# Two hardware loops of an attention kernel written out as straight-line programs, with every wait on a constant

## The chip, the cores and the metric

The kernel runs on one core of a Trainium2 chip. The metric is the device time of one launch in microseconds (us), taken as the median of three runs. The core has five instruction streams that run side by side and meet only at semaphores: TensorE (PE in the profile, its weight loads PEld), VectorE (DVE), ScalarE (ACT), GpSimd (POOL) and SyncE (SP). SP does no arithmetic here: it issues every transfer, including the transposes that the transfer engines (DMA) make.

## The reference, cut to what matters

```
h   = relu(layernorm(x))                          # x is 4096 x 512
q   = h @ Wq.T + bq ; k = key @ Wk.T + bk ; v = value @ Wv.T + bv
s   = (q @ k.T) / sqrt(4096) * adj                # adj is 4096 x 4096, zeros and ones
s   = where(abs(s) < 1e-5, -1e9, s)
out = x + (softmax(s) @ v) @ Wm.T + bm
```

One head of attention over 4096 rows of width 512, masked by an adjacency matrix, with a normalisation ahead of it and a residual behind it.

## The kernel before, in words

All wide products are made of float16 matrix multiplications. Each float32 operand is split into a high and a low float16 half, and a product is the sum of three of the four half products (`THREE`), so that 4 slices of the inner dimension make 12 instructions into one bank of PSUM.

The program has three stages after a short set-up of weights.

- **Value stage** (about 57 to 148 us). Eight groups of 512 rows of `value` go through split, transpose, multiplication (line 615), and bn_stats of `x` runs beside it.
- **Query stage** (about 148 to 290 us). Eight groups of 512 rows of `h` are split, transposed and multiplied (line 646), and the result goes through ACT (line 780), DVE (line 1054) and POOL (line 515) into a scratch in memory. Beside it `v` is split in two halves: ACT makes the high half (line 804), DVE the low one (line 1071). Keys are split by ACT (line 797) and DVE (line 1065) and transposed by SP (line 415) in every second group.
- **Main stage** (about 270 us to the end). 32 blocks of 128 query rows. Block `b` has 8 chunks `c` of 512 keys. Per chunk PE makes 12 instructions for the scores of block `b` (line 666), and behind them 12 for the product of probabilities and `v` of an earlier block (line 686). That second product lags by 11 chunks (`VLAG`), so that it is chunk `c - 3` of block `b - 1` where `c` is 3 or more. ACT takes a chunk of scores out of PSUM (line 826); DVE multiplies by the mask (line 1088); ACT makes the absolute value (line 849); DVE turns it into a penalty (line 1106) and adds it with a row maximum (line 1109). A block later ACT takes the exponential (line 833), and ACT and DVE split the probabilities into halves (lines 843 and 1096), 1024 columns at a time.

The probabilities then have to be transposed: SP issues four transposes per block, here called T0 to T3 (line 495). T1 holds the operand of the product at `c = 5`. What matters for the order on SP's queue is that it is one queue, and each instruction waits in its place. Per block `b` it holds: load of `q` for `b + 1` (line 398); T0; store of the finished rows of block `b - 2` (line 471), which waits for the semaphore `s_fin`; T1; half a mask load (line 402); T2; load of `x` rows (line 480); T3; the other half of the mask.

`s_fin` comes from DVE. In `finish` DVE makes a reciprocal (line 1124), scales it (line 1126) and writes the finished rows (line 1131). `finish` stands in DVE's program behind the work on chunk 3, thus behind its row maximum (line 1109). So T1 of a block waits, through the store in front of it, for DVE's chunk 3, although T1's own operands are ready earlier.

Each stage is run by a helper. `group_phase` runs groups -2, -1, 0 as written-out code, groups 1 to 4 in a hardware loop of two turns with two groups each, and 5 to 7 as written-out code. `main_phase` runs blocks 0 to 3 as written-out code, blocks 4 to 29 in a hardware loop of 13 turns with two blocks each (an even one, then an odd one), and 30 to 33 as written-out code. Every engine has its own loop with its own counter. In a loop the group or block number is a register, so addresses and the numbers that semaphores are compared with are worked out in registers; in written-out code they are constants. The functions `group` and `block` are the same for both.

Of the kernel before, what the change touches and what calls it, by code (L numbers as in the profile page):

```python
# [5 lines left out]
def adjacency_attention(  # L6
# [34 lines left out]
    NT = N // P  # L41
# [3 lines left out]
    NS = NT // CT  # L45
# [13 lines left out]
    with ctx:  # L59
# [207 lines left out]
        def group_phase(eng, group):  # L267

            for s in (-2, -1, 0):
                group(s, s % 2)  # L270
            with eng.Fori(1, NS - 4, 2) as s:
                group(s, 1)
                group(s + 1, 0)
            for s in (NS - 3, NS - 2, NS - 1):
                group(s, s % 2)
# [36 lines left out]
        def main_phase(eng, block):  # L312

            for b in range(4):
                block(b, b % 2)
            with eng.Fori(4, NT - 3, 2) as b:
                block(b, 0)
                block(b + 1, 1)
            for b in range(NT - 2, NT + 2):
                block(b, b % 2)  # L320
# [21 lines left out]
        def _(sp):  # L342
# [16 lines left out]
            def group(s, par):  # L359
# [23 lines left out]
                for half in range(2):  # L383
                    if inside(s, NS, 1) and not early(s, -1):
# [8 lines left out]
                        ).then_inc(s_vT[half], 16)  # L393

            group_phase(sp, group)

            def load_q(b, par):
# [21 lines left out]
            def group(s, par):  # L419
# [28 lines left out]
                if inside(s, NS):  # L448
                    for f in range(DT):
# [5 lines left out]
                        if key_at(s, par, f):  # L455
                            transpose_key(*key_at(s, par, f))

            group_phase(sp, group)
            store_q(NS - 1, 1)
            for half in range(2):  # L460
# [25 lines left out]
            def transpose(b, j):  # L486
# [5 lines left out]
                if not (early(b, 1) and j < 2):  # L492
# [3 lines left out]
                                       ).then_inc(s_pT[j % 2], 16)  # L496

            main_phase(sp, block)
            for par in range(2):
                sp.wait_ge(s_out[par], 16 * (NT // 2))  # L500
# [3 lines left out]
        def _(gp):  # L504
# [6 lines left out]
            def group(s, par):  # L511
                for f in range(DT):
# [6 lines left out]
                    if inside(s, NS, 2) and 0 <= half < 2:  # L519
# [3 lines left out]
                        else:  # L523
# [4 lines left out]
                                                ALU.mult, ALU.mult).then_inc(s_hhi, 1)  # L528

            group_phase(gp, group)  # L530

            def block(b, par):
                if isinstance(b, int) and b >= NT:
# [3 lines left out]
                                        ALU.add).then_inc(s_xb, 1)  # L537

            main_phase(gp, block)


        @block_.tensor
        def _(pe):
# [109 lines left out]
            def block(b, par):  # L653
                for c in range(NC):
# [16 lines left out]
                    if at:  # L671
# [16 lines left out]
                        last.then_inc(s_pv, 1)  # L688

            main_phase(pe, block)  # L690


# [469 lines left out]
```

## Time and profile before

| | before |
|---|---|
| three runs, us | 1627.67, 1629.97, 1630.98 (median 1629.97) |
| profiled execution, first to last instruction, us | 1626.7 |
| PE busy | 1560.1 us (96%), 7060 instructions |
| DVE busy | 864.5 us (53%) |
| ACT busy | 746.2 us (46%) |
| POOL busy | 124.3 us (8%) |
| instruction fetch packets | 18 in queue 8, 15 in queue 14 |

The page lists the time of the profiled execution as its span alone; the three runs are other executions, timed from outside. PE is busy nine tenths or more of nearly every slice from 100 us on, apart from the query stage, and its granted clock is 1.00 of full speed in the main stage. A busy share near one means that only single short waits of PE are left to find, which the shares of the page cannot show; they are in the waits and the timeline of one block.

### The profile page before, as it was taken

To read this page: it belongs to the slowest core of one execution; us is meant where nothing else is said; L and a number is where in the kernel's file an instruction comes from. 1 tells how busy PE (TensorE), PEld (TensorE's weight loads), DVE (VectorE), ACT (ScalarE), POOL (GpSimd) and SP (SyncE) were. 2 spreads that over 40 slices of the span, in tenths; PEclk is the share of its full clock that TensorE was granted. 3 is DMA by queue.
4 is the path that set the end of the run, shared out by engine and by line. 5 is a ranking of instruction groups with operands and counts; after the bars stand their busy time and mean duration, and the time that the engine had idled before them with its cause. 6 is when DMAs were issued, how large, how long until landed. Compare 5 with 4: busy or idle time off the path is not lost.

```text
span 1626.7 us, 20292 instructions
## 1 busy us (share of the span) xinstructions
PE 1560.1 (96%) x7060; PEld 699.9 (43%) x7060; DVE 864.5 (53%) x1654; ACT 746.2 (46%) x972; POOL 124.3 (8%) x87
## 2 busy tenths in 40 slices
PE   8898878899999999999999999999999999999998
PEld 4343323344444444444444444444444444444443
DVE  2786987654444545444545454445444444444442
ACT  2576456644444444444444444444444444444442
POOL 0001664000000000000000000000000000000000
PEclk9999999999999999999999999999999999999999
DMA  9998989644444444444444444444444444444544
GB/s 340 248 280 210 235 213 230 183 121 112 113 117 114 116 122 122 122 122 122 122 122 122 122 118 117 119 122 121 113 109 118 115 117 119 122 122 122 123 91 78
DMA packets 416435, 231.15 MB, mean 142 GB/s; under 512 B 370065, under 2 KB 378257, under 8 KB 407954
## 3 DMA queue, kind: packets, MB, share of 16 engines
q1 hardware_dynamic: 416402, 230.73, 56.3%
q8 instruction: 18, 0.29, 0.1%
q14 instruction: 15, 0.12, 0.0%
HBM read 121.64 MB, written 16.78 MB: 85 GB/s over the span
## 4 chain that ended last, share of the span: by engine, by line
PE 68%; DMA 10%; DVE 9%; ACT 4%; SPq 4%; issue 3%; POOL 1%; DVEq 0%; POOLq 0%; ACTq 0%
PE bank L686 32%; PE bank L666 30%; DMA arena<-arena 8%; PE bank L615 3%; DVE arena L1096 2%; SPq L415 2%; ACT arena L843 2%; ACT arena L826 1%; DVE arena L1131 1%; DVE arena L1109 1%; PE bank L557 1%; SPq L390 1%; DMA q_scratch<-arena 1%; DVE arena L1021 1%; SPq L471 1%
## 5 line engine op out<-in xcount | busy, mean ns | idle before, releaser
L686 PE MATMUL bank<-v_sb,arena 128*128 128x512 f16 x3072 | 705.5, 380 | 14.4 <-DMA arena<-arena 13.1
L666 PE MATMUL bank<-key_sb,arena 128*128 128x512 f16 x3072 | 705.0, 380 | 10.6 <-DMA arena<-q_scratch 8.1
L826 ACT ACTIVATE arena<-bank,c_cur,inv_qk 128x512 f32<-128x512 f32 x256 | 198.3, 775 | 585.7 <-PE bank L666 584.9
L686 PEld LDWEIGHTS bank<-v_sb,arena 128*128 128x128 f16 x3072 | 298.3, 98 | 386.2 <-DMA arena<-arena 30.6
L666 PEld LDWEIGHTS bank<-key_sb,arena 128*128 128x128 f16 x3072 | 300.7, 98 | 375.1 <-DMA arena<-q_scratch 9.1
L1088 DVE TENSOR_TENSOR arena<-arena 128x512 f32<-128x512 f32 x256 | 178.0, 695 | 375.3 <-ACT arena L826 373.8
L1096 DVE SCALAR_TENSOR_TENSOR arena<-arena 128x1024 f16<-128x1024 f32 x128 | 156.8, 1226 | 160.7 <-ACT arena L843 160.7
L849 ACT ACTIVATE arena<-arena 128x512 f32<-128x512 f32 x256 | 159.4, 623 | 136.4 <-DVE arena L1088 136.4
L1109 DVE CUSTOM_DVE_ANT_0 arena<-arena 128x512 f32<-128x512 f32 x256 | 183.6, 717 | 37.2 <-DVE arena L1106 0.5
L1106 DVE TENSOR_SCALAR arena<-arena 128x512 f32<-128x512 f32 x256 | 109.5, 428 | 87.1 <-ACT arena L849 87.1
L536 POOL TENSOR_TENSOR arena<-arena,out_bias 128x512 f32<-128x512 f32 x32 | 48.3, 1509 | 1261.7 <-DMA arena<-in_x_dram 1261.7
L843 ACT ACTIVATE arena<-arena 128x1024 f16<-128x1024 f32 x128 | 134.1, 1048 | 10.9 <-DMA arena<-arena 7.5
L833 ACT ACTIVATE arena<-arena,neg_max 128x4096 f32<-128x4096 f32 x32 | 118.3, 3697 | 2.2 <-DVE neg_max L1118 2.2
L646 PE MATMUL bank<-arena 128*128 128x512 f16 x384 | 92.6, 405 | 23.2 <-DMA arena<-arena 13.9
L615 PE MATMUL bank<-arena 128*128 128x512 f16 x384 | 85.3, 385 | 2.5 <-DMA arena<-arena 2.5
L646 PEld LDWEIGHTS bank<-arena 128*128 128x128 f16 x384 | 38.7, 103 | 76.7 <-issue 31.9
L615 PEld LDWEIGHTS bank<-arena 128*128 128x128 f16 x384 | 37.6, 99 | 49.5 <-DMA arena<-arena 3.8
L515 POOL TENSOR_TENSOR arena<-arena 128x512 f16<-128x512 f32 x32 | 53.5, 1674 | 56.4 <-DVE arena L1054 56.4
L804 ACT ACTIVATE v_sb<-v_sb,sc 128x512 f16<-128x512 f32 (+1 forms) x32 | 22.9, 717 | 45.4 <-DVE v_sb L1071 45.4
L1071 DVE SCALAR_TENSOR_TENSOR v_sb<-v_sb,sc 128x512 f16<-128x512 f32 (+1 forms) x32 | 37.3, 1167 | 7.5 <-ACT v_sb L804 7.5
L1131 DVE SCALAR_TENSOR_TENSOR arena<-bank,rden,arena 128x512 f32<-128x512 f32 x32 | 24.0, 751 | 19.0 <-PE bank L686 15.7
L526 POOL TENSOR_SCALAR arena<-arena 128x1024 f16<-128x1024 f32 x16 | 21.7, 1354 | 143.8 <-ACT arena L721 139.1
(125 smaller groups left out, 454.6 us busy)
## 6 DMA issues: line engine op xcount, KB each, us to landing
arena<-in_adj_dram SPq DMA_DIRECT2D x64, 1024.0 KB, 5.7
key_sb<-in_L_gnn_key_dram SPq DMA_DIRECT2D x2, 4096.0 KB, 19.8
arena<-in_L_gnn_value_dram SPq DMA_DIRECT2D x8, 1024.0 KB, 5.8
arena<-in_x_dram SPq DMA_DIRECT2D x16, 512.0 KB, 7.0
arena<-in_x_dram SPq DMA_DIRECT2D x8, 1024.0 KB, 6.1
q_scratch<-arena SPq DMA_DIRECT2D x16, 512.0 KB, 3.6
arena<-q_scratch SPq DMA_DIRECT2D x32, 256.0 KB, 5.1
arena<-in_x_dram SPq DMA_DIRECT2D x32, 256.0 KB, 3.3
```

The source lines that it names most:

```text
L615: last = nc.tensor.matmul(bank[4 + r][:, :], rowT[par][:, r, hv, d, :], c_pair[:, d, hc, :], start=(i == 0), stop=(i == 3 * DT - 1))
L646: last = nc.tensor.matmul(bank[4 + f][:, :], a_pair[:, e, ha, f * P:(f + 1) * P], rowT[par][:, :, hh, e, :], start=(i == 0), stop=(i == 3 ...
L666: last = nc.tensor.matmul(bank[c % 4][:, :], qT[:, par, f, hq, :], k16[:, c * CT:(c + 1) * CT, hk, f, :], start=(i == 0), stop=(i == 3 * D ...
L686: last = nc.tensor.matmul(o[:, :], pT[j % 2][:, hp, vc % 2 * CT + k, :], v16[:, m, hv, :], start=(m == 0 and i == 0), stop=(m == NT - 1 an ...
L826: nc.scalar.activation(probs[par][:, c * 512:(c + 1) * 512], bank[c % 4][:, :], ACT.Identity, scale=inv_qk[:, 0:1], bias=c_cur[:, par:par ...
L833: nc.scalar.activation(probs[1 - par], probs[1 - par], ACT.Exp, bias=neg_max[:, 1 - par:2 - par], scale=1.0, accum_out=den[:, 1 - par:2 - ...
L843: nc.scalar.activation(p_pair[j % 2][:, 0:1024], probs[1 - par][:, j * 1024:(j + 1) * 1024], ACT.Copy, scale=PSCALE).then_inc(s_phi, 1)
L849: nc.scalar.activation(adj_half[c // 4][:, (c % 4) * 512:(c % 4 + 1) * 512], probs[par][:, c * 512:(c + 1) * 512], ACT.Abs).then_inc(s_abs, 1)
L1088: nc.vector.tensor_tensor(chunk, chunk, small, ALU.mult).then_inc(s_times, 1)
L1096: nc.vector.scalar_tensor_tensor(p_pair[j % 2][:, 1024:2048], probs[1 - par][:, j * 1024:(j + 1) * 1024], PSCALE, p_pair[j % 2][:, 0:1024] ...
L1106: nc.vector.tensor_scalar(small, small, LIMIT, MASKED, ALU.is_lt, ALU.mult).then_inc(s_mask, 1)
L1109: nc.vector.tensor_tensor_reduce(out=chunk, in0=chunk, in1=small, scale=1.0, scalar=-3.0e38, op0=ALU.add, op1=ALU.max, accum_out=chunk_max ...
```

## The change

In both helpers the hardware loop becomes a loop of the Python that writes the program. The same groups and blocks follow each other in the same order on every engine, with constants for all addresses and for all numbers that a semaphore is compared with. The instructions that advance a counter, work out a register and branch are gone. Where a wait on a register had to stand as an instruction of its own, the constant stands on the instruction that waits.

```
@@ -268,7 +268,7 @@
             for s in (-2, -1, 0):
                 group(s, s % 2)
-            with eng.Fori(1, NS - 4, 2) as s:
+            for s in range(1, NS - 4, 2):
                 group(s, 1)
                 group(s + 1, 0)
             for s in (NS - 3, NS - 2, NS - 1):
@@ -313,7 +313,7 @@
             for b in range(4):
                 block(b, b % 2)
-            with eng.Fori(4, NT - 3, 2) as b:
+            for b in range(4, NT - 3, 2):
                 block(b, 0)
                 block(b + 1, 1)
             for b in range(NT - 2, NT + 2):
```

The program gets longer: matrix instructions as written stand 2194 times on PE before (a loop body counted once) and 6994 times now; on DVE all instructions go from 846 to 2069, on ACT from 527 to 1141, on SP from 341 to 715, on POOL from 85 to 102.

DVE's program of an even block of the loop (block 4), at `finish`, before:

```order
L1124 RECIPROCAL rden<-den 128x1 [waits s_exp]
L1126 TENSOR_SCALAR rden<-rden,inv_pv 128x1 [waits s_rd]
L1129 REGISTER_ALU [waits s_rden]
L1131 SCALAR_TENSOR_TENSOR arena<-bank,rden,arena 128x512 [waits s_xb,s_pv]
L1087 REGISTER_ALU [waits s_adj1]
L1088 TENSOR_TENSOR arena<-arena 128x512 [waits s_score]
```

and the same place of the same block now:

```order
L1124 RECIPROCAL rden<-den 128x1 [waits s_exp]
L1126 TENSOR_SCALAR rden<-rden,inv_pv 128x1 [waits s_rd]
L1131 SCALAR_TENSOR_TENSOR arena<-bank,rden,arena 128x512 [waits s_xb,s_pv,s_rden]
L1088 TENSOR_TENSOR arena<-arena 128x512 [waits s_score,s_adj1]
L1091 COPY c_cur<-c_all 128x1
```

Between the scaled reciprocal and the finished rows stood a register instruction that held the wait for `s_rden`; it is gone, and the wait is with the others. In the odd block of a turn that register instruction stood nowhere, since the register was already worked out.

SP's queue of a block of the loop (block 4), from the load of `q` to T1, before:

```order
L398 ISA [waits s_qk]
L398 DMA arena<-q_scratch 128x1024
L490 ISA
L493 ISA [waits s_plo]
L495 DMA_TRANSPOSE arena<-arena 128x16x128 [waits s_pv]
L471 ISA [waits s_fin]
L471 DMA out_dram<-arena 128x512
L490 REGISTER_ALU
L495 DMA_TRANSPOSE arena<-arena 128x16x128 [waits s_plo,s_pv]
```

and now, to the mask load behind T1:

```order
L398 DMA arena<-q_scratch 128x1024 [waits s_qk]
L495 DMA_TRANSPOSE arena<-arena 128x16x128 [waits s_plo,s_pv]
L471 DMA out_dram<-arena 128x512 [waits s_fin]
L495 DMA_TRANSPOSE arena<-arena 128x16x128 [waits s_plo,s_pv]
L402 DMA arena<-in_adj_dram 128x2048 [waits s_masked]
```

The store of finished rows carries its own wait for `s_fin`, where a separate instruction took the wait and set the address, and no register instruction stands between the store and T1. The order of the transfers is the same.

## Rows read from the trace of the kernel before

**Rows 1.** The page's chain that ended last, shares of the span by engine.

```profile
PE 68%; DMA 10%; DVE 9%; ACT 4%; SPq 4%; issue 3%; POOL 1%; DVEq 0%; POOLq 0%; ACTq 0%
```

**Rows 2.** Stretch, its us, busy PE PEld DVE ACT POOL; clock, DMA: blocks 1-3, loop.

```profile
314.50:399.50 85.00, 85.00 (x396) 38.41 (x394) 48.65 (x95) 42.07 (x53) 2.95 (x2) 1.00 0.46 115
526.00:1489.00 963.00, 957.94 (x4422) 430.59 (x4421) 473.30 (x944) 420.82 (x507) 35.72 (x23) 1.00 0.48 119
```

**Rows 3.** Waits in 526 to 1489 us: us in total, times, longest us.

```profile
PEld bank L686 <- DMA arena<-arena: 16.4, 23, 0.9
```

**Rows 4.** Timeline, even loop block 14: start us, us, instruction, idle time before it.

```profile
859.30 0.69 DVE L1109 CUSTOM_DVE_ANT_0 arena<-arena 128x512 f32<-128x512 f32 x1
...
860.53 0.75 DVE L1131 SCALAR_TENSOR_TENSOR arena<-bank,rden,arena 128x512 f32<-128x512 f32 x1 [0.21 <-DVE rden L1126]
...
861.46 0.36 SPq L471 DMA_DIRECT2D out_dram<-arena  x1
...
862.04 2.01 SPq L495 DMA_TRANSPOSE arena<-arena  x1
...
863.41 2.75 PE L666 MATMUL bank<-key_sb,arena 128*128 128x512 f16 x12
...
866.49 2.76 PE L686 MATMUL bank<-v_sb,arena 128*128 128x512 f16 x12 [0.33 <-DMA arena<-arena]
```

**Rows 5.** Timeline, odd loop block 15: the same places.

```profile
901.24 0.69 DVE L1109 CUSTOM_DVE_ANT_0 arena<-arena 128x512 f32<-128x512 f32 x1
...
903.79 2.04 SPq L495 DMA_TRANSPOSE arena<-arena  x1
...
905.35 2.75 PE L666 MATMUL bank<-key_sb,arena 128*128 128x512 f16 x12
...
908.18 2.76 PE L686 MATMUL bank<-v_sb,arena 128*128 128x512 f16 x12
```

**Rows 6.** Timeline, written-out block 30: the same places.

```profile
1528.58 0.69 DVE L1109 CUSTOM_DVE_ANT_0 arena<-arena 128x512 f32<-128x512 f32 x1
...
1529.64 0.75 DVE L1131 SCALAR_TENSOR_TENSOR arena<-bank,rden,arena 128x512 f32<-128x512 f32 x1
...
1530.09 2.75 PE L686 MATMUL bank<-v_sb,arena 128*128 128x512 f16 x12
...
1530.41 0.35 SPq L471 DMA_DIRECT2D out_dram<-arena  x1
...
1530.92 2.15 SPq L495 DMA_TRANSPOSE arena<-arena  x1
...
1532.68 2.75 PE L666 MATMUL bank<-key_sb,arena 128*128 128x512 f16 x12
...
1535.37 2.76 PE L686 MATMUL bank<-v_sb,arena 128*128 128x512 f16 x12
```

**Rows 7.** Instruction queues, 313 to 498 us: packets, MB, share of 16 engines.

```profile
q8 instruction: 7, 0.11, 0.2%
q14 instruction: 4, 0.03, 0.1%
```

**Rows 8.** Transfers by queue, 500 to 1520 us: the only queue listed.

```profile
q1 hardware_dynamic: 221204, 121.87, 48.0%
```

**Rows 9.** Timeline of written-out block 3, and transfers by queue at 404.8 to 405.2.

```profile
400.92 2.08 SPq L495 DMA_TRANSPOSE arena<-arena  x1
...
405.68 0.82 PE L686 MATMUL bank<-v_sb,arena 128*128 128x512 f16 x3 [0.24 <-DMA arena<-arena]
...
q14 instruction: 1, 0.01, 4.8%
```

**Rows 10.** Timeline of the query stage, first group of the loop.

```profile
184.78 1.64 DVE L1071 SCALAR_TENSOR_TENSOR v_sb<-v_sb,sc  x1
...
186.64 0.72 ACT L804 ACTIVATE v_sb<-v_sb,sc  x1 [2.48 <-DVE v_sb L1071]
...
189.43 2.35 DVE L1065 SCALAR_TENSOR_TENSOR arena<-key_sb,sc,arena 128x2048 f16<-128x2048 f16 x1 [0.88 <-ACT arena L797]
```

More of the change, by code:

```diff
@@ L270, in group_phase @@
                 group(s, s % 2)
-            with eng.Fori(1, NS - 4, 2) as s:
+            for s in range(1, NS - 4, 2):
                 group(s, 1)
@@ L315, in main_phase @@
                 block(b, b % 2)
-            with eng.Fori(4, NT - 3, 2) as b:
+            for b in range(4, NT - 3, 2):
                 block(b, 0)
```

## Prediction

> **What bounds the kernel now.** I read the chain of waits first: 68% of the span is PE, 3% "issue" [rows 1]. So anything that does not let PE start a product earlier is worth nothing in the main stage, whatever it saves on DVE, ACT or SP. Then the busy time by stretch, since written-out blocks and loop blocks stand side by side in this one trace. In written-out blocks 1 to 3 PE is busy 85.00 of 85.00 us; in the loop 957.94 of 963.00 us [rows 2]. The granted clock is 1.00 in both (2.4 GHz), so the missing 5 us are waits and not a slower clock. The waits of the loop name one place: weight loads of line 686 wait for a transpose, 23 times in the 23 blocks of the stretch, 16.4 us together [rows 3]. Weight loads run ahead of the products, so PE itself loses less than that.
>
> The timeline of one block shows which transpose. PE starts a group of 12 instructions 2.59 us after the one before (1530.09 to 1532.68) [rows 6]. In even loop block 14 the product at `c = 5` starts at 866.49, its scores at 863.41: 866.49 - 863.41 - 2.59 = 0.49 us late. In odd loop block 15 it is 908.18 - 905.35 - 2.59 = 0.24 us, in written-out block 30 it is 1535.37 - 1532.68 - 2.59 = 0.10 us [rows 4 to 6]. The operand is T1, and T1 is late because SP holds it behind the store that waits for DVE.
>
> **The change part by part.** *Hand-over to T1 (26 blocks).* I take the time from DVE's row maximum of chunk 3 (line 1109) to the issue of T1 on SP: 862.04 - 859.30 = 2.74 us in the even loop block, 903.79 - 901.24 = 2.55 us in the odd one, 1530.92 - 1528.58 = 2.34 us in the written-out one [rows 4 to 6]. Where the 0.40 us of the even block lie can be read from the rows. From line 1109 to line 1131 it is 1.23 us against 1.06: 0.17 us, the register instruction that waits for `s_rden`. From the end of line 1131 to the store it is 861.46 - 861.28 = 0.18 us against 0.02: 0.16 us, the wait that stands alone ahead of the store. From the end of the store to T1 it is 0.22 us against 0.16: 0.06 us, the register instruction ahead of T1. The odd block lacks the first of them, hence 0.21 us. All of them go, and the code becomes that of block 30. The transpose itself does not change: from issue to PE's start it takes 4.45 us in block 14 and 4.45 us in block 30.
>
> What is late next? 0.49 - 0.40 = 0.09 us stay in an even block and 0.24 - 0.21 = 0.03 us in an odd one. T1 is still the last to arrive, just about, so the whole saving counts: 13 x 0.40 + 13 x 0.21 = 7.9 us. T0, T2 and T3 cost nothing in the written-out stretch, where PE shows no gap [rows 2].
>
> *Counters, branches and registers elsewhere in the main stage.* On ACT, POOL and in the rest of DVE's block they cost PE nothing: every other wait of PE is already covered in the loop as it is in written-out code, and what covers it is PE's own 41 us per block (16 x 2.59). I set 0; were the cover gone, the lateness left over in rows 4 and 5 could shrink as well, 13 x 0.09 + 13 x 0.03 = 1.6 us at most. Also 0 for the back edge of PE's own loop, which falls between two groups without a gap in the loop's listed waits.
>
> *Fetching the longer program (26 blocks).* Inside the loop no instruction is fetched at all: from 500 to 1520 us all 221204 packets are in queue 1 [rows 8]. From 313 to 498 us, written-out blocks and the first turn, there are 7 packets in queue 8 and 4 in queue 14 [rows 7], some 2.5 per block, so about 65 more will run through the loop's blocks. The volume is nothing (0.3% of the engines' share). What can cost is a packet that stands in the way of T1's end. One is in the trace: in block 3 a packet of queue 14 goes out at 404.8 to 405.2, when T1 is about to land, and T1 takes 405.68 - 400.92 = 4.76 us instead of 4.45 [rows 9, 6]: 0.31 us late. The lower end is 0, since block 30 with the same code shows no such delay. The rate of the trace (one of the four written-out blocks 2, 3, 30, 31) gives 6.5 blocks and 2.0 us; every block hit would be 26 x 0.31 = 8.1 us. I take 4 blocks, 1.2 us: four blocks are few to take a rate from, and 2.5 short packets in 41 us seldom meet one landing.
>
> The Trainium skill (Runtime: NRT & Kernel Launch, section Instruction fetch mechanics) says that a sequencer streams a long program by itself and that crossing a block of code is mostly hidden. By that this term would be 0 and the sum 1.2 us lower. The trace agrees for most of the written-out blocks and not for block 3, with its 4.76 us.
>
> *Query stage.* The loop has two turns with one odd group each that hands `v` and keys from DVE to ACT and back. DVE ends line 1071 at 184.78 + 1.64 = 186.42 and ACT starts line 804 at 186.64, 0.22 us later [rows 10]; the nearest hand-over on constants is 0.02 us [rows 6]. DVE then waits 0.88 us for ACT before the key split (line 1065) [rows 10], and nothing else is ready, so about 0.2 us per turn come through: 2 x 0.2 = 0.4 us. The ends are 0 (transfers fill the gap) and 2 x 0.88 = 1.8 us (the whole wait). In the value stage PE's products set the pace of the loop's groups, and I set 0; the price without this cover is one hand-over of 0.22 us in each of four groups, 0.9 us.
>
> **The sum.** -7.9 + 1.2 - 0.4 = -7.1 us. The span of the profiled execution goes from 1626.7 to 1619.6 us. The median of the runs stands 3.3 us above that span; I carry this over unchanged: 1629.97 - 7.1 = 1622.9 us.
>
> **The rivals.**
>
> *PE becomes free of gaps.* Lateness vanishes whole: 13 x (0.49 + 0.24) = 9.5 us, no packet costs anything, and 0.4 us in the query stage: 1620.1 us. For it: block 30 keeps only 0.10 us. Against it: that 0.10 us is there, and block 3.
>
> *The saving is taken up again.* T1 is issued earlier, but lands no earlier in many blocks because a fetch packet sits in its way, or the hand-overs in the middle of the program are slower than at its end. With 0.31 us in two thirds of the blocks: 17 x 0.31 = 5.3 us against 8.3 us, 1627.0 us; that is no change within what can be told. For it: the one observed hit, and the end of T1's write is where a wait shows. Against it: blocks 2, 30 and 31. That the loop's registers cost nothing, so that the change does nothing, is spoken against by the three gaps of rows 4 beside rows 6.
>
> *Code fetch takes over, slower.* The long packets are those of queue 8: 0.2% of 16 engines over 185 us is 5.9 us for 7 packets, 0.85 us each [rows 7]. If such a packet stood in front of T1's last write, T1 would be late by up to its length. At 0.85 us in every second block (13 x 0.85 = 11.1 us) the time is 1629.97 - 8.3 + 11.1 = 1632.8 us. It decides from 10 blocks on (8.3 / 0.85), and shows as slower from 14. For it: T1 has no slack left, and there are about 1.5 such packets per block. Against it: none of the seven fell on a T1 in the written-out blocks so visibly, as PE shows no gap in blocks 1 to 3 [rows 2].
>
> The Trainium skill (DMA: Bandwidth & Descriptors, section Queues, rings and completion order) states that each transfer engine takes turns between its queues by whole packets. This bears on the last rival: one fetch packet would hold up one engine's part of a transpose. The 4.76 us of block 3 fit it.
>
> **How the numbers follow.** What three runs of this kernel can tell from no change is about 0.2%, 3.3 us. The forecast of 1622.9 us has 0.70, its own range 1621 to 1625 (fetch between 0 and 2.0 us plus the spread of the runs). PE free of gaps has 0.12, the saving taken up again 0.13, code fetch 0.05. Faster by over 0.2% (below 1626.7): 0.70 + 0.12 + a small part of the third, 0.83. Within: 0.13. Slower by over 0.2%: 0.04. The range of 1619.0 to 1626.8 us takes in the gapless case and the near side of the third.
>
> **What would show it.** If right: from line 1109 of chunk 3 to T1 about 2.34 us in every block, 2.59 us between nearly all groups of PE, weight loads of line 686 waiting some 0.71 - 0.31 = 0.4 us per block instead of 16.4 / 23 = 0.71 [rows 3], and a period of about 41.5 us. Fetch packets now run through the whole main stage, and any block whose T1 takes over 4.6 us should have one at its landing. The forecast is wrong if DVE, ACT or SP shows idle stretches that no semaphore explains (late code), if T1 takes longer in most blocks, or if the query stage moves by more than 2 us either way.

## The result, and the profile after

The changed kernel takes 1624.86 us (median of 16 runs, 1623.77 to 1628.31), the kernel before 1628.68 us in the runs made beside it (16 runs, 1627.33 to 1633.17). The ratio is 0.9973, 95% interval 0.9966 to 0.9981: 4.4 us faster, between 3.1 and 5.5 (the two medians alone differ by 3.8). The forecast was 1622.9 us and a gain of 7.1 us. The direction and the mechanism of the gain came out; the gain is some 3 us smaller than the sum, and the rest of the document is about where these went.

The profiled execution has a span of 1622.7 us and a time of 1624.47 us. Its page first: the two instruction queues, the chain that ended last by engine, and the products of probabilities and `v` (busy us, mean ns, then idle time ahead of them).

```profile
q8 instruction: 55, 0.90, 0.2%
q14 instruction: 32, 0.26, 0.0%
...
PE 82%; DMA 5%; DVE 4%; SPq 3%; issue 3%; ACT 2%; POOL 1%; DVEq 0%; POOLq 0%; ACTq 0%
...
L686 PE MATMUL bank<-v_sb,arena 128*128 128x512 f16 x3072 | 706.2, 380 | 10.5 <-DMA arena<-arena 10.4
```

PE has grown from 68% to 82% of the chain [rows 1], and DMA has fallen from 10% to 5%: most of the links that went through a transpose are gone. There are 87 instruction packets where there were 33, 54 more (the prediction said about 65). Next, busy time by stretch (the columns of [rows 2]) and the waits of the weight loads of line 686 in the second stretch (us in total, times, longest us).

```profile
314.50:399.50 85.00, 84.97 (x388) 38.08 (x387) 47.42 (x92) 42.86 (x55) 3.00 (x2) 0.99 0.49 115
526.00:1489.00 963.00, 961.17 (x4445) 432.94 (x4444) 470.53 (x953) 421.87 (x508) 30.85 (x23) 1.00 0.50 121
```

```profile
PEld bank L686 <- DMA arena<-arena: 11.2, 23, 1.2
```

In the former loop PE is missing 1.8 us of 963 instead of 5.1 [rows 2]. The weight loads still wait 23 times, but 11.2 us instead of 16.4 [rows 3]; the longest wait is 1.2 us where it was 0.9. Fewer gaps, then, and some longer ones. In the first stretch PE is as busy as before but makes 388 instructions instead of 396, at a granted clock of 0.99 instead of 1.00; this comes up again under the early stages. The timeline of block 14 (start, duration, engine, line) shows an ordinary block:

```profile
858.53 0.69 DVE L1109 CUSTOM_DVE_ANT_0 arena<-arena 128x512 f32<-128x512 f32 x1
...
859.59 0.75 DVE L1131 SCALAR_TENSOR_TENSOR arena<-bank,rden,arena 128x512 f32<-128x512 f32 x1
...
860.37 0.34 SPq L471 DMA_DIRECT2D out_dram<-arena  x1
...
860.86 2.08 SPq L495 DMA_TRANSPOSE arena<-arena  x1
...
862.64 2.75 PE L666 MATMUL bank<-key_sb,arena 128*128 128x512 f16 x12
...
865.27 2.76 PE L686 MATMUL bank<-v_sb,arena 128*128 128x512 f16 x12
```

Compare it with [rows 4]. From the row maximum to T1 it is 860.86 - 858.53 = 2.33 us instead of 2.74; T1 to PE's start is 4.41 us; and the product starts 865.27 - 862.64 - 2.59 = 0.04 us late instead of 0.49. Block 10 is another kind:

```profile
691.62 0.69 DVE L1109 CUSTOM_DVE_ANT_0 arena<-arena 128x512 f32<-128x512 f32 x1
...
692.68 0.75 DVE L1131 SCALAR_TENSOR_TENSOR arena<-bank,rden,arena 128x512 f32<-128x512 f32 x1
...
693.46 0.34 SPq L471 DMA_DIRECT2D out_dram<-arena  x1
...
694.29 1.48 SPq L495 DMA_TRANSPOSE arena<-arena  x1
...
695.73 2.75 PE L666 MATMUL bank<-key_sb,arena 128*128 128x512 f16 x12
...
699.23 2.76 PE L686 MATMUL bank<-v_sb,arena 128*128 128x512 f16 x12 [0.74 <-DMA arena<-arena]
```

Between the end of the store (693.80) and T1 there are 0.49 us instead of 0.15, with no semaphore to explain them: SP's own queue stood still for a third of a microsecond. (Idle stretches that no semaphore explains were one of the signs that the prediction had named against itself; they show at two places.) T1 then took 4.94 us to PE's start instead of 4.45. The product is 699.23 - 695.73 - 2.59 = 0.91 us late. Transfers by queue from 695 to 696 us show why this block differs from its neighbours:

```profile
q14 instruction: 1, 0.01, 2.2%
```

A packet of queue 14 goes out at 695.17, 0.88 us after T1's issue. Of the 18 packets of that queue from 500 to 1520 us four fall between T1's issue and its landing, in three blocks: 10, 20 and 25. These are the late blocks of the stretch, with 0.91, 0.58 and 0.81 us; block 30, with a packet at 2.25 us behind T1's issue, is 0.48 us late. Blocks 2 and 18, 0.19 us each, are late without one. All others lie between 0.02 and 0.11 us. In block 25 SP stood still as in block 10.

Added up over blocks 2 to 31, the lateness at `c = 5` is 4.7 us where it was 11.0: 6.3 us gained. From the row maximum of chunk 3 in block 2 to the end of the span it is 1622.7 - 359.40 = 1263.3 us, and before 1626.7 - 357.08 = 1269.6 us: again 6.3 us. But block 2 comes 2.3 us later than it did before, so that 4.0 us are left in the span. That shift and the late blocks were the questions for the runs.

### The profile page after: what moved, and what is told of

It is laid out like the page before. It is cut to its first block, busy times and chain, and to the rows that moved or that the text cites. A ratio compares the mean times of both kernels' runs of the same rounds, so it can differ in the third digit from the quotient of the medians.

```text
span 1622.7 us, 18341 instructions
## 1 busy us (share of the span) xinstructions
PE 1562.0 (96%) x7060; PEld 701.3 (43%) x7060; DVE 861.4 (53%) x1654; ACT 746.8 (46%) x972; POOL 119.4 (7%) x87
## 4 chain that ended last, share of the span: by engine, by line
PE 82%; DMA 5%; DVE 4%; SPq 3%; issue 3%; ACT 2%; POOL 1%; DVEq 0%; POOLq 0%; ACTq 0%
PE bank L686 39%; PE bank L666 38%; PE bank L615 3%; DMA arena<-arena 3%; DMA q_scratch<-arena 1%; PE bank L557 1%; SPq L415 1%; SPq L390 1%; POOL arena L515 1%; DVE v_sb L1071 1%; SPq L429 1%; DMA arena<-in_x_dram 1%; DVE arena L1096 1%; DVE arena L1013 1%; ACT arena L797 0%
## 5 line engine op out<-in xcount | busy, mean ns | idle before, releaser
L686 PE MATMUL bank<-v_sb,arena 128*128 128x512 f16 x3072 | 706.2, 380 | 10.5 <-DMA arena<-arena 10.4
L1109 DVE CUSTOM_DVE_ANT_0 arena<-arena 128x512 f32<-128x512 f32 x256 | 179.2, 700 | 37.1 <-DVE arena L1106 0.5
L536 POOL TENSOR_TENSOR arena<-arena,out_bias 128x512 f32<-128x512 f32 x32 | 43.3, 1354 | 1262.9 <-DMA arena<-in_x_dram 1262.9
L646 PE MATMUL bank<-arena 128*128 128x512 f16 x384 | 94.5, 410 | 20.7 <-DMA arena<-arena 11.2
L804 ACT ACTIVATE v_sb<-v_sb,sc 128x512 f16<-128x512 f32 x32 | 22.9, 717 | 44.3 <-DVE v_sb L1071 44.3
L1071 DVE SCALAR_TENSOR_TENSOR v_sb<-v_sb,sc 128x512 f16<-128x512 f32 x32 | 39.0, 1219 | 5.9 <-ACT v_sb L804 5.9
```

The lines of the kernel that those rows point to most:

```text
L646: last = nc.tensor.matmul(bank[4 + f][:, :], a_pair[:, e, ha, f * P:(f + 1) * P], rowT[par][:, :, hh, e, :], start=(i == 0), stop=(i == 3 ...
L686: last = nc.tensor.matmul(o[:, :], pT[j % 2][:, hp, vc % 2 * CT + k, :], v16[:, m, hv, :], start=(m == 0 and i == 0), stop=(m == NT - 1 an ...
L1109: nc.vector.tensor_tensor_reduce(out=chunk, in0=chunk, in1=small, scale=1.0, scalar=-3.0e38, op0=ALU.add, op1=ALU.max, accum_out=chunk_max ...
```

## Experiments

The theory was that the whole gain is the hand-over to T1, that the late blocks come from queue 14 (the code of DVE, ACT, SP and POOL) because T1 has no slack, and that the 2.3 us at block 2 are the spread of the early stages from one execution to the next. The main rival was that written-out groups cost these 2.3 us; others were that PE's longer code or the mere removal of PE's loop shows in the time. Each run is judged by its time, by the length of its main stage (from the row maximum of chunk 3 in block 2 to the end of the span), and by its late blocks.

### Only the main stage written out

```
         def main_phase(eng, block):
...
-            with eng.Fori(4, NT - 3, 2) as b:
+            for b in range(4, NT - 3, 2):
```

> Only the loop of the main stage is written out; the two group loops stay hardware loops. Before against after in their traces: the main stage gained 6.3 us (lateness of the product at c = 5 summed over blocks 2 to 31 falls from 11.0 to 4.7 us), and block 2 reached its T1 2.3 us later. Theory A (writing out the group loops costs those 2.3 us): block 2 is reached as early as before (T1 of block 2 at 359.4 us), and the time is 6.3 us under before, ratio 0.9961. Theory B (the 2.3 us are what the transfer-bound early stages differ by from execution to execution): the ratio is that of the full change, 0.9973, within 0.0005.

Measured: 1625.7 us (9 runs) beside 1630.66 us, ratio 0.9969 (0.9957 to 0.9981). The main stage is 1621.2 - 358.31 = 1262.9 us, as in the full change. Late blocks are 3, 8, 9, 24 and 30, with 0.43, 0.49, 0.56, 0.24 and 0.62 us, and each of the five has a packet of queue 14 between T1's issue and its landing. So the main stage alone makes the gain; with the code moved, other blocks are hit. The ratio lies between the 0.9961 of theory A and the 0.9973 of theory B, and both are in its interval. Block 2 comes 1.2 us later than in the first profile of before, although the groups are still loops here. That speaks against the rival without settling it.

### Only the groups written out

```
-            with eng.Fori(1, NS - 4, 2) as s:
+            for s in range(1, NS - 4, 2):
```

> Only the group loops of the value and query stages are written out; the main stage keeps its hardware loop. Theory A: block 2 reached 2.3 us later, time 2.3 us over before, ratio 1.0014. Theory B: ratio between 0.9997 and 1.0000, since the hand-overs of the query stage gain 0.25 us in each of two turns. Both: lateness in the main loop as before, 0.49 and 0.27 us in even and odd blocks.

Measured: 1629.77 us (12 runs) beside 1630.66 us of before, ratio 0.9998 (0.9989 to 1.0007). The main stage is 1627.6 - 358.71 = 1268.9 us, with the waits of before (16.4 us at line 686). The interval leaves a cost of at most 0.07%, 1.1 us, and shuts out the 2.3 us of theory A (ratio 1.0014). For the stages ahead of block 2 alone it leaves up to 1.8 us, since the main stage of this profile is 0.7 us shorter than before. That the query stage's hand-overs got shorter can be read in POOL's waits for DVE (line 515). In the changed kernel two of these rows, one for each former turn, wait 5.40 us:

```profile
195.02 1.54 POOL L515 TENSOR_TENSOR arena<-arena 128x512 f16<-128x512 f32 x1 [5.40 <-DVE arena L1054]
...
225.79 1.53 POOL L515 TENSOR_TENSOR arena<-arena 128x512 f16<-128x512 f32 x1 [5.40 <-DVE arena L1054]
```

With the groups as loops (the kernel with only the main stage written out) the same two wait 0.25 us longer:

```profile
195.44 1.54 POOL L515 TENSOR_TENSOR arena<-arena 128x512 f16<-128x512 f32 x1 [5.65 <-DVE arena L1054]
...
226.45 1.53 POOL L515 TENSOR_TENSOR arena<-arena 128x512 f16<-128x512 f32 x1 [5.64 <-DVE arena L1054]
```

The shorter wait does not always shorten the stage. From one of the two rows to the other it is 30.77 us in the changed kernel and 31.01 us with the groups as loops, but 31.17 us in the kernel of this run (194.93 to 226.10), whose waits are 5.41 us.

### The main stage written out on DVE and SP alone

```
-        def main_phase(eng, block):
+        def main_phase(eng, block, flat=False):
...
+            if flat:
+                for b in range(4, NT - 3, 2):
+                    block(b, 0)
+                    block(b + 1, 1)
+            else:
+              with eng.Fori(4, NT - 3, 2) as b:
...
-            main_phase(sp, block)
+            main_phase(sp, block, True)
...
-            main_phase(dve, block)
+            main_phase(dve, block, True)
```

> In the main stage only DVE and SP are written out; PE, ACT and POOL keep their loops, and so do all group loops. If the hand-over to T1 is all that the main stage gained by, the time from the row maximum of chunk 3 to T1 is 2.34 us in every block as in the full change, and the main stage gains as much as there, 6.3 us or more. Packets of queue 8 are gone from the loop's blocks. If the blocks that stay late (10, 20, 25, 30 in the full change, 0.5 to 0.9 us each) are due to packets of queue 14 that DVE and SP fetch, two to four late blocks stay; if they were due to PE's packets in queue 8 or to ACT's, none stays and the gain is 8 us.

Measured: 1624.87 us (6 runs) beside 1630.66 us, ratio 0.9965 (0.9952 to 0.9979), the same gain as the full change within the interval. The hand-over is 2.33 to 2.36 us in all blocks but block 9, where SP stands still again and it is 2.66 us. Late are block 4 and the five blocks of the kernel with only the main stage written out, by 0.23 to 0.61 us, and each has a packet of queue 14 at its T1, in blocks 3, 8, 24 and 30 within 0.1 us of the same distance from its issue. Six late blocks are more than the two to four expected. In blocks 8, 9 and 24 only DVE and SP have new code, so it is theirs that hits them; block 3 has such a packet in the kernel before too [rows 9]. The main stage is 1623.5 - 358.88 = 1264.6 us, a gain of 5.0 us where 6.3 or more were expected, although the lateness at `c = 5` is only 4.1 us. Most of what is missing went at the very end: the last 96 products take 22.58 us instead of the changed kernel's 20.89, and the granted clock is 0.79 from 1596 to 1604 us where it is 1.00 in the changed kernel. Transfers by queue from 500 to 1520 us: PE's queue 8 is as good as silent here, and blocks are late all the same.

```profile
q14 instruction: 13, 0.11, 0.0%
q8 instruction: 1, 0.02, 0.0%
```

PE's code is not what makes these blocks late. Which of the two engines gives how much was not run apart; by the rows it is 0.17 us on DVE in even blocks, and the rest on SP.

### The main stage written out on PE alone

The same edit, with the flag on PE's call and on no other.

```
-            main_phase(pe, block)
+            main_phase(pe, block, True)
```

> Main stage written out on PE alone; all other engines keep their loops. Theory (late blocks come from packets of queue 14, the code of DVE, ACT, SP and POOL, and the gain from DVE's and SP's hand-over): queue 8 has over 50 packets and queue 14 about 15, hand-over to T1 stays 2.74 and 2.55 us, sum of lateness at c = 5 stays 10 to 11 us; time within 0.1% of before. Rival (PE's long packets of 0.85 us hit T1 too): the sum of lateness grows by 2 us or more and the kernel is 0.1% to 0.3% slower. Second rival (PE's own loop costs time): faster by 1 us or more.

Measured: 1631.89 us (10 runs) beside 1630.78 us, ratio 1.0006 (0.9996 to 1.0016). Now the 36 packets between 500 and 1520 us are all of queue 8, and the waits are those of before [rows 3] to the tenth:

```profile
q8 instruction: 36, 0.59, 0.2%
```

```profile
PEld bank L691 <- DMA arena<-arena: 16.4, 23, 0.9
```

(Line 691 is line 686 of the other kernels.) So queue 8 carries PE's code, and queue 14 that of the others. PE's own loop costs nothing that can be told, and its long packets make no block late: in blocks 2 to 31 none of them fell between an issue of T1 and its landing. What one would cost at a T1 without slack no run shows. The main stage is 1628.7 - 358.24 = 1270.5 us, 0.9 us longer than before; 0.3 us of it are lateness at `c = 5`, and the last 96 products take 21.44 us instead of 20.89. Both are small beside the interval of the ratio, 1.6 us to either side.

### T1 ahead of the store, everything else as before

```
                 transpose(b - 1, 0)
+                transpose(b - 1, 1)
                 if not early(b, 2):
                     sp.wait_ge(s_fin, b - 1)
                     sp.dma_start(row(out_t, b - 2), x_row[:, par, :]).then_inc(s_out[par], 16)
-                transpose(b - 1, 1)
```

> The kernel before with all its loops, but T1 stands ahead of the store of finished rows on SP's queue. If T1 is late only because it waits behind that store, it is issued as soon as its operand is there (line 1096 of chunk 3 ends some 3 us before T1's issue in before), lateness falls to 0 in every block, and the time is 10 to 11 us under before, ratio 0.9935, better than the full change without writing out any loop. If instead T1 is late by its own operand or by the transfer queue, the time stays within 3 us of before.

Measured: 1617.04 us (6 runs) beside 1630.66 us, ratio 0.9932 (0.9918 to 0.9946). All loops, registers and separate waits are still there, and the kernel is 11 us faster than before and clearly faster than the change. The timeline of block 10: T1 now goes out ahead of DVE's row maximum and has 694.39 - 687.35 = 7.04 us until PE wants it.

```profile
687.35 1.71 SPq L495 DMA_TRANSPOSE arena<-arena  x1
...
687.70 0.69 DVE L1109 CUSTOM_DVE_ANT_0 arena<-arena 128x512 f32<-128x512 f32 x1
...
688.93 0.75 DVE L1131 SCALAR_TENSOR_TENSOR arena<-bank,rden,arena 128x512 f32<-128x512 f32 x1 [0.21 <-DVE rden L1126]
...
691.80 2.75 PE L666 MATMUL bank<-key_sb,arena 128*128 128x512 f16 x12
...
694.39 2.75 PE L686 MATMUL bank<-v_sb,arena 128*128 128x512 f16 x12
```

The register wait is still in DVE's rows (0.21 us ahead of line 1131) and nobody pays for it. Lateness is 0.00 us in every block from 2 to 31. The change makes the way to T1 shorter; this edit takes T1 off that way.

### T1 ahead of the store, and everything written out

The edit above, made in the changed kernel.

> Everything written out as in the change, and T1 also ahead of the store on SP's queue. Theory (fetch packets of queue 14 cost time only because T1 has no slack): with T1 issued some 3 us before the store, packets at its landing cost PE nothing; no block from 2 to 31 is late by over 0.1 us though about 32 packets of queue 14 and 55 of queue 8 run; the time is that of the loops with T1 first (0.9932 of before, 1617 us), 0.5 us less at most for the query stage: ratio 0.992 to 0.994. Rival (a longer program costs time wherever it runs, by an engine standing still for its code or by packets in the early stages): 2 us or more above T1 first in the loops, ratio 0.9945 or higher, with gaps of PE that no T1 explains.

Measured: 1618.68 us (6 runs) beside 1630.78 us, ratio 0.9931 (0.9916 to 0.9945), within 0.0001 of the loops with T1 first. Busy time by stretch shows PE without a gap:

```profile
526.00:1489.00 963.00, 963.00 (x4464) 436.57 (x4462) 470.84 (x953) 424.04 (x511) 29.64 (x23) 1.00 0.50 122
```

The packets are as many as in the changed kernel, but for one (transfers by queue, 500 to 1520 us):

```profile
q8 instruction: 37, 0.61, 0.2%
q14 instruction: 17, 0.14, 0.0%
```

In block 10 SP still stands still: T1 goes out 0.02 us ahead of the row maximum instead of 0.36, and a packet of queue 14 follows it 0.89 us later.

```profile
688.38 2.87 SPq L495 DMA_TRANSPOSE arena<-arena  x1
...
688.40 0.69 DVE L1109 CUSTOM_DVE_ANT_0 arena<-arena 128x512 f32<-128x512 f32 x1
...
692.51 2.75 PE L666 MATMUL bank<-key_sb,arena 128*128 128x512 f16 x12
...
695.11 2.75 PE L686 MATMUL bank<-v_sb,arena 128*128 128x512 f16 x12
```

The product follows its scores by 2.60 us, no later than anywhere. At the same place the product was 0.91 us late when T1 had no slack. Here packets of queue 8 fall on T1 as well: in block 5 one goes out 0.35 us behind its issue, and T1 lands after 4.66 us instead of 4.28; that block is not late either. The theory holds, and with slack the written-out program neither gains nor loses anything that can be told; the interval hides up to some 2 us. This was also the place where the rival (a longer program costs time wherever it runs) would have shown, with a ratio of 0.9945 or more; that is the upper end of the interval.

### Both kernels once more

The changed kernel, word for word:

> The changed kernel, word for word, in one more profiled execution. Theory (the later arrival of the main stage, 2.3 us at block 2 in the first profile, is the spread of the early stages from one execution to the next): block 2 is reached anywhere between 356 and 360 us, and the sum of lateness is 3.5 to 6 us with three to six late blocks, each with a packet of queue 14 at its T1; whether they are blocks 10, 20, 25 and 30 again is open. Rival (the written-out groups cost the early stages 2.3 us): block 2 again at 359 us or later.

Measured: span 1626.4 us, main stage 1626.4 - 362.95 = 1263.5 us. The late blocks are 10, 20, 25 and 30 again, with 0.94, 0.54, 1.42 and 0.46 us. Block 10 in its timeline:

```profile
696.86 0.34 SPq L471 DMA_DIRECT2D out_dram<-arena  x1
...
697.69 1.49 SPq L495 DMA_TRANSPOSE arena<-arena  x1
...
699.13 2.75 PE L666 MATMUL bank<-key_sb,arena 128*128 128x512 f16 x12
...
702.66 2.55 PE L686 MATMUL bank<-v_sb,arena 128*128 128x512 f16 x11 [0.77 <-DMA arena<-arena]
```

The same 0.49 us stand between the end of the store and T1. That the same four blocks are hit in both executions speaks for the place of the code in the program, and not chance, as what picks them. The sum of lateness over blocks 2 to 31 is 4.9 us, where 4.7 had been. Block 2 is reached at 362.95 us, outside the 356 to 360 of the theory and on the rival's side (359 us or later).

The kernel before, word for word:

> The kernel before, word for word, in one more profiled execution. Theory (spread of the early stages): block 2 is reached up to 2 us away from the 357.1 us of the first profile; the sum of lateness in the main stage repeats at 10 to 11 us. Rival (written-out groups cost 2.3 us): 357.1 us again within 0.5 us.

Measured: span 1627.2 us, main stage 1627.2 - 357.59 = 1269.6 us, sum of lateness 11.0 us. So the lateness of both kernels repeats within 0.2 us; what does not repeat is the arrival at block 2. Here it moved by 0.5 us only, at the edge of the rival's sign.

### What the early stages show

Six profiles with the groups as loops reach block 2 between 356.18 and 358.88 us, four with written-out groups at 356.89, 358.71, 359.40 and 362.95 us. In the first profile of the changed kernel the shift begins in the value stage, where a group's products wait for a transpose (1.20 us here):

```profile
107.72 3.62 PE L615 MATMUL bank<-arena 128*128 128x512 f16 x16
...
112.54 10.53 PE L615 MATMUL bank<-arena 128*128 128x512 f16 x48 [1.20 <-DMA arena<-arena]
```

With the groups as loops (only the main stage written out) such waits come too, at other groups and longer:

```profile
111.94 10.53 PE L615 MATMUL bank<-arena 128*128 128x512 f16 x48 [0.56 <-DMA arena<-arena]
...
125.50 2.77 PE L615 MATMUL bank<-arena 128*128 128x512 f16 x12 [3.02 <-DMA arena<-arena]
```

Which of the later groups of this stage wait, and how long, differs from profile to profile.

About half of the shift comes later. The first scores of block 1 start at 297.39 us instead of 296.28, 1.1 us later than before; at block 2 it is 2.3 us. In between PE waits for the transpose of its first product, and the clock that it is granted falls. Here are these 12 products before, in the changed kernel, and in the kernel with T1 first and everything written out:

```profile
310.28 4.45 PE L686 MATMUL bank<-v_sb,arena 128*128 128x512 f16 x12 [3.46 <-DMA arena<-arena]
...
311.70 5.30 PE L686 MATMUL bank<-v_sb,arena 128*128 128x512 f16 x12 [3.78 <-DMA arena<-arena]
...
311.56 2.76 PE L686 MATMUL bank<-v_sb,arena 128*128 128x512 f16 x12 [3.78 <-DMA arena<-arena]
```

From 310 to 318 us the granted clock is 0.79, 0.57 and 1.00: the engine ran a part of the first two stretches at the lower of its two levels (1.2 GHz), and none of the third. The last two waited the same 3.78 us. So the wait alone does not set the clock here, and in the kernel before the 1.00 of the main stage holds only behind this place. In the second profile of the changed kernel the same products take 5.06 us, at 0.57 from 313 to 321 us.

Against the rival stand the ratios 0.9998 of the groups alone and 0.9931 against 0.9932 of the two kernels with T1 first, which differ by the whole change. For it stand the two late arrivals of the changed kernel.

But the accident of one profile is not likely the whole cause either. The main stage and the time outside the span (1.8 us now, 2.1 before) make 6.3 + 0.3 = 6.6 us of gain, and the 16 runs show 4.4 us (3.1 to 5.5): in the mean 2.2 us are lost ahead of block 2, and 1.1 at the least, if the main stage takes in every run what it takes in the profiles. The same reckoning gives 6.7 + 0.3 - 5.1 = 1.9 us (0.0 to 3.9) with only the main stage written out, where the groups are loops, and 11.1 + 0.3 - 11.3 = 0.1 us, give or take 2.4, with T1 first and everything written out. No one part of the change accounts for all of these. What costs the 2 us stays open: a cost of the written-out groups between 1.1 and 1.8 us would fit the runs, though it would not explain the loss with the groups as loops. Times from different sittings do not help, as the kernel before itself has medians of 1628.68, 1630.66 and 1630.78 us in the three.

## Why the prediction was right or wrong, point by point

| term, us | predicted | measured in the profiles |
|---|---|---|
| hand-over to T1, 26 blocks | -7.9 | -8.1 |
| fetch of the longer program | +1.2 | +1.8, net |
| up to block 2 | -0.4 | +2.3 |
| outside the span | 0 | -0.3 |
| sum | -7.1 | -4.3 |

The predicted time of 1622.9 us lies 2.0 us below the median, less than the 2.8 us by which the sum missed. That is luck: it carried over 3.3 us between the span and the median of three runs, and with the changed kernel these are 1624.86 - 1622.7 = 2.2 us (0.3 of the difference is the table's row on the time outside the span). With the median of the 16 runs of before, 1628.68 us, the same sum would have given 1621.6 us.

**The hand-over was right.** It is 2.33 us in 28 of the 30 blocks, predicted 2.34. The loop blocks 4 to 29 were 10.4 us late in all and are 3.9 us late now. Without what their three hits cost over an ordinary block (2.1 us now) and without the hit that block 5 had before (0.78 us against 0.27 in the odd blocks, 0.5 us), it is 9.9 us against 1.8: 8.1 us. The run on DVE and SP alone, with the same short hand-over, shows that it is theirs.

**The counters elsewhere were rightly set to nothing.** The run with PE written out alone (1.0006) shows it for PE; for ACT and POOL it follows from the run with DVE and SP alone, which gains as much as all engines together, within some 2 us.

**The fetch term was undersized per hit, and its reasoning was wrong.** The number of blocks was nearly right: three of the 26, and block 30. But a hit costs 0.4 to 0.85 us over an ordinary block (up to 1.35 in the second profile) and not 0.31: the one hit of [rows 9] was the cheap kind, a packet late in T1's flight, and in blocks 10 and 25 SP itself stands still for 0.33 us besides. Together the four cost 2.5 us. The kernel before had hits of its own in blocks 3 and 5 (0.3 and 0.5 us), and block 2 is 0.1 us later than it was: net, 8.1 - 6.3 = 1.8 us of the hand-over's gain are lost in the main stage. It was also wrong to treat a hit as a matter of chance: the places repeat. The 2.5 us lie above the 2.0 us that the forecast's range allowed for fetch, and under the 8.1 us of every block hit.

The Trainium skill (Runtime: NRT & Kernel Launch, section Instruction fetch mechanics) says that crossing into the next block of code is mostly hidden. The traces agree wherever the transfer has slack, 0.00 us in all blocks with T1 first, and disagree in the four blocks where it has none, by 0.46 to 1.42 us. The Trainium skill says in the same section that a taken branch breaks the sequential prefetch and that, where its target lies outside the two pages held, the page has to be fetched before execution goes on. No run here shows that cost: 13 turns ran without one fetched packet [rows 8], and loops and straight code are level once T1 is early.

**The early stages were the step that failed.** The hand-over in each turn of the query stage got shorter as predicted, 0.25 us for 0.2. But the sum took it for granted that the main stage then begins earlier by that much, and carried the rest over unchanged. Block 2 came 2.3 us later in the profile, and the 16 runs bear out a loss of about 2 us in the mean. The prediction had named a shift of over 2 us in the query stage as what would speak against it; a shift of that size came, but from the value stage, where groups wait for transposes, and from the start of the main stage, where PE was granted the lower clock for longer. Why it is there in the mean stays open. A term with a spread of plus or minus 2 us belonged in the range, not a saving of 0.4 us.

**The rivals.** PE did not become free of gaps by the change, as the residual 0.02 to 0.11 us and the four hits show; it did by the other order. The saving was taken up again in four blocks, not in two thirds of them. Code fetch did not take over: no late block of any profile has a packet of queue 8, on which that rival rested, between T1's issue and its landing. It was the place of these packets that kept the rival away; their cost at such a T1 was not measured. The prediction's own point against it was weak, as its stretch for blocks 1 to 3 ends at 399.5 us, ahead of the late product of block 3 at 405.68 [rows 2, 9].

**Where the prediction should have gone further.** It saw that T1 waits in its place behind a store that it does not need, and priced only how long that store takes to release it. The whole lateness, 11.0 us in blocks 2 to 31, was there to be taken, and T1 ahead of the store took it: 0.0068 x 1630.66 = 11.1 us.

## What to carry to other kernels

Where one queue issues transfers in order, look first at what stands in front of the transfer that the busiest engine waits for: a move of one line gave 11 us here, and writing out 26 blocks on five engines 4. Straight-line code takes register work off the path, but only work on the path counts, and it brings code packets at fixed places, which cost nothing where a transfer has a few microseconds of slack and up to 1.4 us where it has none. A gain in a stage that ends on transfers is not to be added to a gain behind it without a term for the spread of its arrival.

## What the runs showed of the hardware that was not expected

- SP's queue stood still for 0.33 us, with no semaphore open, at two places of its own straight program (blocks 10 and 25), at the same places in two executions, and again at both with T1 first. In all six cases a packet of queue 14 goes out 0.64 to 0.90 us behind the issue that came late. With only the main stage written out, on all engines or on DVE and SP alone, the place is block 9, with a packet 0.75 and 1.06 us behind.
- Time outside the span: the time of a run is 2.1 us longer than its span in the kernel before, with only the groups written out, and with the main stage written out on DVE and SP or on PE alone. It is 1.8 us where the main loops of all five engines are gone (16 runs of the change, 9 with the main stage only, 6 with T1 first and everything written out). The cause of these 0.3 us was not looked for.
- The lateness of a 1260 us stage repeats to 0.2 us between executions, while the arrival at its beginning moves by up to 3.6 us between two executions of the same program (359.40 and 362.95).
- Behind the same wait of 3.78 us, ahead of the same 12 products, PE was granted a mean clock of 0.57 in one program and 1.00 in another (310 to 318 us), and the products took 5.30 us and 2.76 us.
